# Block 0's first FFN work placed in the last attention step, and SBUF laid out anew

### What is the reference?

```python
probs = jax.nn.softmax(logits + causal_mask, axis=-1)          # 16 heads of 8
L = jnp.eye(s) - jnp.tril(probs, -1)
A = jax.scipy.linalg.solve_triangular(L, diagonal(probs)[..., None] * v, lower=True)
...
x = x + ga * (attn_output @ Wd.T + bd)
h = _layernorm(x) * (1 + cb) + sb
q = h @ Wq.T                                                   # queries
sim = einsum('pbthn,hkpn->pbthk', q, keys)                     # similarities, 2 x 4 heads x 128 keys
sx, ix = top_k(sim[0], 8); sy, iy = top_k(sim[1], 8)           # best keys
scores, pk = top_k(all_sums_of(sx, sy), 8)                     # selection, 8 of 64
w = silu(einsum('btd,bthkd->bthk', h, down[indices])) * softmax(scores)   # expert gates
mlp = (silu(h @ Wg.T) * (h @ Wu.T)) @ Wd.T                     # dense half
x = x + gb * (mlp + einsum('bthk,bthkd->btd', w, up[indices]))
```

### What does the change do?

Block 0's attention output is computed from slot FRONT on, where FRONT is the first slot of the last attention step (its rows were solved many steps earlier). Copy, transpose, product, norm, queries and similarities stand at chosen slots of that step on each engine; VectorE takes the best keys and the first part of the selection before the last inverse. The expert gates and gates 0 and 1 stand on TensorE behind the last sums and ahead of the last solve. Queries no longer wait for the gates. Similarities of block 0 go to PSUM buffers 2 and 0 instead of those that the sums use. The down table is loaded behind the last scores as before, the up table only behind the last solved rows, and block 0's `x` rows at the start of the last step. The tiles of both halves have a new order in SBUF, with 56 words left unused, so that what is now written early lies over tiles no longer in use.

```diff
...
+        FRONT = first[STEPS - 1]
+
+        def alike_pair(i, c):
+
+            return pair(c) if i else pb[2 - 2 * (c % 2)]
...
             for s_ in range(STEPS):
+                if s_ + 1 == STEPS:
+                    sp.wait_ge(s["e_lg"], chunk_at[first[s_]])
+                    for b in range(B):
+                        sp.dma_start(xs[:, b, 0:1, :], x[b, 0:P].rearrange("(i p) d -> p i d", p=P)).then_inc(s["xa_ld"], 16)
...
             sp.dma_start(down_s[:, :, :], dT_d).then_inc(s["tab_ld"], 16)
-            sp.dma_start(up_s[:, :, :], up.rearrange("(c p) d -> p c d", p=P)).then_inc(s["tab_ld"], 16)
...
+            sp.wait_ge(s["acur"], 8 * STEPS)
+            sp.dma_start(up_s[:, :, :], up.rearrange("(c p) d -> p c d", p=P)).then_inc(s["up_ld"], 16)
...
@@ ScalarE, in the loop over slots g_
                 shifted_queries(jobs_at[2 * g_ + 1])
+                if g_ == FRONT + 1:
+                    a.wait_ge(s["e_lg"], chunk_at[FRONT])
+                    attention_copied(0)
+                if g_ == FRONT + 2:
+                    attention_turned(0)
+                if g_ == FRONT + 7:
+                    root(0)
+                if g_ == FRONT + 11:
+                    normed_turned(0)
+                if g_ in (FRONT + 12, FRONT + 13):
+                    queries(0, (0, 1) if g_ == FRONT + 12 else (2, 3))
...
-            turn_attention(0)
-            turn_normed(0)
-            gates(0, (0, 1))
+            gates(0, (0,))
+            expert_gates(0)
+            gates(0, (1,))
             solved(STEPS - 1, 0)
             gates(0, (2, 3))
             right_rows(STEPS - 1, 1)
-            queries(0)
             solved(STEPS - 1, 1)
             right_rows(STEPS - 1, 2)
             solved(STEPS - 1, 2)
+            indices_spread(0)
+            exponentials(0)
             right_rows(STEPS - 1, 3)
             solved(STEPS - 1, 3)
-            indices_spread(0)
-            exponentials(0)
-
-            expert_gates(0)
...
@@ TensorE, in the loop over slots g_
                 for k in jobs_at[2 * g_ + 1]:
                     max_job(k)
+                if g_ == FRONT + 2:
+                    attention_transposed(0)
+                if g_ == FRONT + 3:
+                    attention_out(0)
+                if g_ == FRONT + 10:
+                    turn_normed(0)
+                if g_ in (FRONT + 12, FRONT + 13):
+                    queries(0, (0, 1) if g_ == FRONT + 12 else (2, 3))
+                if g_ in (FRONT + 15, FRONT + 16, FRONT + 22, FRONT + 24):
+                    next(alike)
...
-            attention_out(0)
-            turn_normed(0)
             pe.wait_ge(s["exp_done"], CHUNKS)
             pe.wait_ge(s["r_evac"], 2 * STEPS)
-            gates(0, (0, 1))
+            gates(0, (0,))
+            pe.wait_ge(s["tab_ld"], 16)
+            expert_gates(0)
+            pe.wait_ge(s["su_sb"], NCH)
+            gates(0, (1,))
             multiply_inverse(STEPS - 1, 0)
             gates(0, (2, 3))
             add_known(STEPS - 1, 1)
-            queries(0)
             multiply_inverse(STEPS - 1, 1)
-            alike = similarities(0)
-            next(alike)
-            next(alike)
             add_known(STEPS - 1, 2)
-            next(alike)
             multiply_inverse(STEPS - 1, 2)
-            next(alike)
+            pe.wait_ge(s["rT_sb"], 2 * STEPS)
+            pe.wait_ge(s["act"], 4)
+            dense_half(0)
             add_known(STEPS - 1, 3)
-            run(alike)
-            pe.wait_ge(s["rT_sb"], 2 * STEPS)
-            dense_half(0)
             multiply_inverse(STEPS - 1, 3)
-            pe.wait_ge(s["tab_ld"], 32)
-            expert_gates(0)
+            attention_transposed(1)
             attention_out(1)
+            pe.wait_ge(s["up_ld"], 16)
...
@@ VectorE
+                if g_ == FRONT + 5:
+                    attention_out(0)
+                if g_ == FRONT + 10:
+                    normed(0)
+            run(best_keys(0))
+            rest = selection(0)
+            next(rest)
             begin_inverse(STEPS - 1)
-            attention_out(0)
-            normed(0)
             run(inverse(STEPS - 1))
             turn_inverse(STEPS - 1)
+            v.wait_ge(s["acc_done"], 3 * (STEPS - 1))
+            lk(V.tensor_copy(iotap[:, :, :], cst[:, C_IOTA:C_IOTA + TOPK].unsqueeze(2).broadcast_to([P, TOPK, B * RH * TOPK])))
             gates(0)
-            run(best_keys(0))
-            lk(V.tensor_copy(iotap[:, :, :], cst[:, C_IOTA:C_IOTA + TOPK].unsqueeze(2).broadcast_to([P, TOPK, B * RH * TOPK])))
-            run(selection(0))
+            run(rest)
             v.wait_ge(s["acur"], 8 * STEPS)
```

More of the change, by code:

```diff
@@ L29 @@
 NOPS = 2 * (NB - 1)
+OVER_KEYS = 56
 BIG = -1.0e30
@@ L114, in adaln_block @@
             "rdb_ready", "xb_ready", "zb_ready", "pool_link", "rn_ready", "ones_set", "z_ready", "px_done", "acur", "acc_done", "rr_ready",
-            "xa_ld", "xr_ld", "tab_ld",
+            "xa_ld", "xr_ld", "tab_ld", "up_ld",
             "ac_ready", "at_ps", "at_sb", "y_ps", "h2_ready", "var2", "sd2", "h2T_ps", "h2T_sb", "gu_ps", "sg", "act",
@@ L147, in adaln_block @@
         kall = sb("kall", [P, B, G2, S], BF16, at=att)
+        qa = sb("qa", [P, 2, 2, G2, P], BF16, at=att)
+        mx = sb("mx", [P, G2, P], BF16, at=att)
         ldg = sb("ldg", [P, B, NI, H], at=att)
@@ L150, in adaln_block @@
         maskb = sb("maskb", [P, P], BF16, at=att)
-        mx = sb("mx", [P, G2, P], BF16, at=att)
-        qa = sb("qa", [P, 2, 2, G2, P], BF16, at=att)
         prep = ExitStack()
@@ L178, in adaln_block @@
         prep.close()
-        qm = sb("qm", [P, 2, 2, G2, P], BF16, at=att)
+        et = sb("et", [P, 2, 8, P], at=att)
         ed = sb("ed", [P, 4, G2, 2, P], at=att)
-        et = sb("et", [P, 2, 8, P], at=att)
         mraw = sb("mraw", [P, 2, 2, G2, 2], at=att)
@@ L195, in adaln_block @@
         vt = sb("vt", [P, 2 * H, NB], at=att)
+        qm = sb("qm", [P, 2, 2, G2, P], BF16, at=att)
         att.close()
         ffn = ctx
+        su = sb("su", [P, NCH, B, P], at=ffn)
         xs = sb("xs", [P, B, NI, D], at=ffn)
-        h2 = sb("h2", [P, B, D], at=ffn)
         h2T = sb("h2T", [P, B, P], at=ffn)
@@ L207, in adaln_block @@
         sg = sb("sgt", [P, 2, 512], at=ffn)
-        qT = sb("qT", [P, 4, B, P], at=ffn)
         sv = sb("sv", [P, 2, B, RH, TOPK], at=ffn)
@@ L213, in adaln_block @@
         pos = sb("pos", [P, B * RH, TOPK], U32, at=ffn)
+        wsub = sb("wsub", [P, B * RH, TOPK], at=ffn)
+        grid = sb("grid", [P, B * RH * TOPK * TOPK], at=ffn)
         pab = sb("pab", [P, 2, B * RH * TOPK], U32, at=ffn)
-        pabf = sb("pabf", [P, 2, B * RH * TOPK], BF16, at=ffn)
+        wsum = sb("wsum", [P, B * RH], at=ffn)
+        wrs = sb("wrs", [P, B * RH], at=ffn)
+        over_keys = sb("over_keys", [P, OVER_KEYS], U32, at=ffn)
+        qT = sb("qT", [P, 4, B, P], at=ffn)
+        h2 = sb("h2", [P, B, D], at=ffn)
         ivr = sb("ivr", [P, 2, TOPK, B * RH * TOPK], BF16, at=ffn)
@@ L218, in adaln_block @@
         iotap = sb("iotap", [P, TOPK, B * RH * TOPK], BF16, at=ffn)
-        wsub = sb("wsub", [P, B * RH, TOPK], at=ffn)
+        pabf = sb("pabf", [P, 2, B * RH * TOPK], BF16, at=ffn)
         wex = sb("wex", [P, B * RH, TOPK], at=ffn)
-        wsum = sb("wsum", [P, B * RH], at=ffn)
-        wrs = sb("wrs", [P, B * RH], at=ffn)
         lastk = sb("lastk", [P, B * PICKS], at=ffn)
@@ L231, in adaln_block @@
         iotac = sb("iotac", [P, NCH, P // NT], BF16, at=ffn)
-        grid = sb("grid", [P, B * RH * TOPK * TOPK], at=ffn)
-        down_s = sb("down_s", [P, NCH, D], at=ffn)
         up_s = sb("up_s", [P, NCH, D], at=ffn)
@@ L238, in adaln_block @@
         hoty = sb("hoty", [P, 2, NT, NKEY], BF16, at=ffn)
-        su = sb("su", [P, NCH, B, P], at=ffn)
+        down_s = sb("down_s", [P, NCH, D], at=ffn)
         tf = sg[:, 0, :].rearrange("p (b d) -> p b d", b=B)
@@ L555, in _ @@
             sp.wait_ge(s["e_lg"], CHUNKS)
-            for b in range(B):
-                sp.dma_start(xs[:, b, 0:1, :], x[b, 0:P].rearrange("(i p) d -> p i d", p=P)).then_inc(s["xa_ld"], 16)
             sp.wait_ge(s["dT_st"], 16)
             sp.dma_start(down_s[:, :, :], dT_d).then_inc(s["tab_ld"], 16)
-            sp.dma_start(up_s[:, :, :], up.rearrange("(c p) d -> p c d", p=P)).then_inc(s["tab_ld"], 16)
             for b in range(B):
                 sp.dma_start(xs[:, b, 1:NI, :], x[b, P:S].rearrange("(i p) d -> p i d", p=P)).then_inc(s["xr_ld"], 16)
+            sp.wait_ge(s["acur"], 8 * STEPS)
+            sp.dma_start(up_s[:, :, :], up.rearrange("(c p) d -> p c d", p=P)).then_inc(s["up_ld"], 16)
             for i in range(NI):
@@ L753, in rows_solved, with attention_copied, attention_turned, turn_attention @@
                         right_rows(ss, (k + 1) // 2)
-            def turn_attention(i):
+            def attention_copied(i):
```

(37 more changed lines are left out.)

### What does the profiler show before the change?

How to read it: one execution, slowest core, us unless ns; L and a number is a source line. 1 busy time by engine, 2 the same in 40 slices (tenths; PEclk the granted TensorE clock), 3 DMA queues, 4 the chain that set the end, 5 groups by cost and what they waited for, 6 DMA issues and landing times.

```text
span 1873.0 us, 50189 instructions
## 1 busy us (share of the span) xinstructions
PE 1476.9 (79%) x22026; PEld 993.9 (53%) x22056; DVE 1459.0 (78%) x3522; ACT 659.9 (35%) x1007; POOL 137.0 (7%) x137
## 2 busy tenths in 40 slices
PE   6875777878878878888787875697878788878876
PEld 5542555545555555455454453474756565665656
DVE  4655876878768887877987526889898888989896
ACT  3422232333534454445455541313232322223230
POOL 2001111110110011011010110000000000000000
PEclk9867666676967697779888656897979798889888
DMA  7455577322302312212302220000000000000000
GB/s 176 112 145 92 96 114 89 67 66 64 69 12 67 58 53 25 58 34 45 58 3 59 59 91 2 1 2 6 2 6 1 7 7 1 7 1 7 1 7 7
DMA packets 131727, 83.01 MB, mean 44 GB/s; under 512 B 102578, under 2 KB 120116, under 8 KB 127028
## 3 DMA queue, kind: packets, MB, share of 16 engines
q1 hardware_dynamic: 131508, 79.80, 20.8%
HBM read 31.54 MB, written 46.14 MB: 41 GB/s over the span
## 4 chain that ended last, share of the span: by engine, by line
PE 45%; DVE 39%; ACT 7%; issue 5%; DMA 1%; SPq 1%; POOL 1%; DVEq 0%; ACTq 0%; POOLq 0%
DVE mraw L1394 10%; DVE tb L1437 7%; DVE zb L1442 6%; PE pb L1133 5%; PE pb L1158 4%; PE pb L1046 4%; PE pb L1025 3%; PE pb L1147 3%; PE pb L1058 3%; PE pb L988 2%; DVE iv L1495 2%; ACT et L710 2%; PE pb L971 2%; DVE r L1571 2%; DVE sv L1488 2%
## 5 line engine op out<-in xcount | busy, mean ns | idle before, releaser
L1394 DVE TENSOR_REDUCE mraw<-pb 128x2 f32<-128x1024 f32 (+3 forms) x304 | 351.8, 1165 | 142.1 <-PE pb L976 106.5
L710 ACT ACTIVATE et<-pb 128x1024 f32<-128x1024 f32 x224 | 229.4, 1024 | 150.8 <-PE pb L988 149.6
L1437 DVE TENSOR_TENSOR tb<-cst,zb 128x31 f32<-128x31 f32 (+15 forms) x496 | 192.9, 389 | 28.1 <-POOL cst L593 15.1
L1442 DVE TENSOR_TENSOR zb<-zb,tb 128x31 f32<-128x31 f32 (+15 forms) x496 | 176.9, 357 | 13.7
L1147 PE MATMUL pb<-r,hoty 128*128 128x64 bf16 x3072 | 129.0, 210 | 67.5 <-DVE r L1571 55.9
L971 PE MATMUL pb<-kall,qa 64*128 64x512 bf16 (+3 forms) x768 | 140.2, 405 | 53.1 <-DVE mraw L1394 52.0
L1025 PE MATMUL pb<-et,a_all 128*9 128x128 f32 x3584 | 175.0, 325 | 1.0 <-ACT rts L723 0.5
L988 PE MATMUL pb<-qm,kall 64*128 64x128 bf16 x2304 | 137.9, 251 | 40.4 <-ACT ed L710 17.7
L1147 PEld LDWEIGHTS pb<-r,hoty 128*128 128x128 bf16 x3072 | 122.6, 110 | 78.9 <-DVE r L1571 58.3
L1133 PE MATMUL pb<-h2T,down_s 128*128 128x512 f32 x256 | 131.8, 669 | 28.6 <-ACT su L796 28.6
L988 PEld LDWEIGHTS pb<-qm,kall 64*128 64x128 bf16 x2304 | 82.5, 107 | 105.3 <-issue 35.0
(11 more groups left out here) (191 smaller groups left out, 2226.2 us busy)
## 6 DMA issues: line engine op xcount, KB each, us to landing
ed_d<-ed SPq DMA_DIRECT2D x32, 1024.0 KB, 4.6
cst<-ed_d SPq DMA_DIRECT2D x128, 64.0 KB, 5.1
qs_d<-qkp SPq DMA_DIRECT2D x48, 128.0 KB
qa<-qs_d SPq DMA_DIRECT2D x32, 192.0 KB, 4.0
ks_d<-qkp SPq DMA_DIRECT2D x24, 128.0 KB
kall<-ks_d SPq DMA_DIRECT2D x4, 576.0 KB
xin<-L_attn_hidden_states SPq DMA_DIRECT2D x4, 512.0 KB, 10.2
out<-xs SPq DMA_DIRECT2D x8, 256.0 KB, 2.3
```

Source lines behind the costliest of these rows:

```text
L710: nc.scalar.activation(dst, src, ACT.Exp, scale=SCALE).then_inc(s["exp_done"], 1)
L1394: V.reduce_max(mraw[:, bb, :, g0:g0 + count, c0 // 512], unit_bank(k)[:, :].rearrange("p (e n) -> p e n", e=2)[:, :, 0:count * w].rearrang ...
L1437: V.tensor_tensor(tb[:, 0:u, 0:w], xb[:, par, j:j + 1, u:].broadcast_to([P, u, w]), zb[:, par, 0:u, j:j + 1].broadcast_to([P, u, w]), ALU. ...
L1442: V.tensor_tensor(zb[:, par, 0:u, u:], zb[:, par, 0:u, u:], tb[:, 0:u, 0:w], ALU.add).then_inc(s["dve"], 1)
```

### What were the times without the change?

| what | before |
|---|---|
| time, median of 3 (range) | 1875.02 us (1873.43 to 1878.03) |
| the profiled execution: its time, its span | 1874.76 us, 1873.0 us |
| mean granted TensorE clock, share of full | 0.795 |
| TensorE busy | 1476.9 us (79%) |
| VectorE busy | 1459.0 us (78%) |
| ScalarE busy | 659.9 us (35%) |
| GpSimd busy | 137.0 us (7%) |
| chain that ended last | TensorE 45%, VectorE 39%, ScalarE 7% |

### What did the forecast say?

The prediction took the time around the change as one chain: TensorE limits the last attention step, then it waits on VectorE. Saving 29 us behind the reciprocal less 17 us of longer step gave 12 us: 1863 us, range 1848 to 1875.

### Did it help?

Change in run time: -1.2%.

The kernel after took 1850.14 us (median; 1844.80 to 1856.28) against 1875.51 us for the kernel before on the same chip. The ratio is 0.9877, with a 95% interval of 0.9839 to 0.9915: about 25 us, or 1.2%, less.

The account below looks back on a forecast made before the run.

Parts of the forecast that it names:

- The saving behind the reciprocal: From last inverse's reciprocal to first FFN spread: 66 us instead of 99.8, 34 us saved, of which 29 us were taken.
- Gates, substitution and dense half: Behind the last inverse: gates 2 and 3, substitution and dense half were to take about 28 us.
- The expert gates: Beside the inverse: 28 matmuls, 14.41 us at a high clock, about 29 us at half; outlasting it by up to 9 us.
- the 5 us set aside: Behind the reciprocal: 29 us taken as saved instead of 34, as expert gates might outlast the inverse at the low clock.
- the load of the up table: At the end of the stretch before the first spread: about 9 us, started only behind the last solved rows.
- the lengthening of the last attention step: Last attention step: about 20 us of added TensorE work against under 6 us free, plus waits; taken as 17 us longer.
- The wait for the norm: Last attention step: TensorE's in-order queue waits for VectorE's norm, counted within the 17 us of lengthening; no size of its own.
- The sum: Whole kernel: 29 us saved behind the reciprocal against 17 us of longer last step, leaving 12 us.
- The rival of 1883 us: In-order waits and low clock lengthen the last step by 30 us, saving only 22 us; any slower outcome had chance 0.11.

### Why was the prediction right in its direction and low in its size?

The main cause of the gain is the tail, the stretch from the last inverse's reciprocal to the first spread of the FFN: it fell from 99.8 to 68.7 us, since VectorE's norm and best keys went into time in which VectorE had stood idle, and TensorE's expert gates into the time in which it had waited for VectorE's inverse. With the expert gates alone put back, the tail was 80.5 us and the kernel took 1864.99 us. With similarities, best keys and selection put back too, the tail was 92.4 us and the kernel took 1877.6 us, 1.0033 of before (0.9996 to 1.0070). So of the 31.1 us, output, norm and queries gave 7.5 us, similarities, best keys and selection (with the place of the dense half) 11.8 us, and the expert gates 11.8 us. The last of these kernels still has the new order in SBUF and the new loads, so the gain does not come from those.

The time of 1850.14 us lies in the stated range of 1848 to 1875 us, near its fast end, while the forecast itself was 1863 us.

- **The saving behind the reciprocal.** The prediction took 29 us and the traces show 31.1 us. Within it, the inverse was put at 28.8 us from the reciprocal and took 32.1 us, since GpSimd's copies now run beside its first products; with those copies held back it took 29.8 us. Gates, substitution and dense half, put at about 28 us, took 26.5 us. The expert gates, priced from a row with 28 of their 32 matmuls, all ran in 15.6 us at a granted clock of 0.93 and did not outlast the inverse, so the 5 us set aside for that were not needed. That the sum came so near is partly luck, since these misses went against each other.
- **What sets the end of that stretch.** The prediction named the load of the up table, about 9 us behind the last solved rows. The spread did start 10.0 us behind them (1169.6 to 1179.63), but the load took 6.6 us from issue to landing and so was there by about 1176.3 us; the DMA moved nothing more from 1176 us on. The one-hot products ended at 1179.53 us, 0.1 us ahead of the spread, and the same 0.1 us stands between them in two more profiles, with the norm's transposes two slots later and with GpSimd's copies held. VectorE's list came last, after it had waited 7.5 us for ScalarE's copy of the indices. The number was near, the reason was another.
- **The step that failed: the lengthening of the last attention step, put at 17 us, was 9.1 us.** The added work was sized well (about 20 us forecast, 18.2 us measured). The prediction set it against under 6 us of free time, as if the rest of the step kept its pace. It did not: the step's own matmuls fell from 65.4 to 53.2 us, with a granted clock of 0.75 against 0.62, while idle time grew by 3.1 us. A second profile of the kernel before gave 76.8 us at 0.60, so the low clock there was not one odd execution. With unused matmuls in the shapes of queries and similarities added to the kernel before, 10.45 us of them, the time stayed at 1.0001 of before (0.9978 to 1.0024) and the step's clock was 0.70. So 10.45 us of such work cost no time that these runs can tell from nothing. What makes the clock rise stays open. It rose there some 7 us before the first added matmul, and in the last 30 us of that step it was 0.50, as low as without them. It was 0.69 to 0.84 in the last 30 us only of the four kernels that have block 0's similarities and best keys in the step, and 0.50 to 0.56 in the four profiles without.
- **The wait for the norm.** The prediction counted TensorE's wait for VectorE's norm as a cost of the step; it was 3.3 us. With the norm's transposes, the queries and the first similarities two slots later, that wait was gone, the step took 75.4 us at a clock of 0.85, and the kernel took 1839.40 us, 0.9806 of before (0.9740 to 0.9871), an interval that still overlaps with that of the kernel after. Whether the wait or the new places made the step shorter is not shown: in the run with GpSimd's copies held, the wait was 1.4 us and the step took 84.5 us all the same.
- **The sum.** 29 - 17 = 12 us were forecast and 31.1 - 9.1 = 22.0 us came in these two stretches of the profiled executions. The other 5.7 us of their difference lie elsewhere. The 3.6 us ahead of the last step are no more than what one kernel differs by: the second profile of the kernel before reached that mark 8.2 us sooner than the first. The 2.1 us behind the first spread come back: that rest took 665.7 to 666.0 us in the three profiles with the expert gates beside the inverse and 667.5 to 667.8 us in the five others. Why is not shown.

The rival of 1883 us had waits and a low clock lengthen the last step by 30 us and only 22 us saved behind it. That did not come: the step grew by 9.1 us at a clock of 0.75. A part of it was real: output, norm and queries by themselves lengthened the step by 8.2 us, more than the 7.5 us that they saved behind it.

### What carries over to other kernels?

Look for the stretch in which each engine in turn waits for the other, and move whole stages into the other's idle time; here output, norm and queries by themselves paid nothing, but best keys could only follow them there, and best keys and expert gates brought the gain. Do not price work added to a busy TensorE stretch at its own length alone: read the granted clock of that stretch, take a second profile, and bound the term from both sides. Where an in-order engine gets a step of another's chain into its list, try it one or two slots later, where the input is ready; here that went with a step about 9 us shorter in one profile.

### What did the runs show of the hardware?

**The clock in a busy stretch.** TensorE's granted clock stayed at or near its lower level, 1.2 GHz, in a stretch with hardly any idle time. Busy time in the last 30 us of the last step: of the kernel before, of the kernel before with unused wide matmuls added, of the kernel after, and of the kernel after with the norm's transposes, queries and first similarities two slots later:

```profile
1075.40:1105.40 30.00, 27.33 (x648) 20.20 (x648) 0.00 (x1) 15.03 (x26) 0.00 (x0) 0.56 0.14 45
1082.21:1112.21 30.00, 28.73 (x590) 21.60 (x588) 0.00 (x0) 12.90 (x23) 0.00 (x0) 0.50 0.14 46
1080.94:1110.94 30.00, 26.56 (x692) 20.61 (x682) 14.87 (x99) 15.47 (x27) 0.00 (x0) 0.70 0.19 59
1072.35:1102.35 30.00, 25.80 (x792) 20.53 (x792) 16.05 (x108) 17.01 (x29) 0.00 (x0) 0.84 0.27 63
```

TensorE was busy for 28.73 of 30 us at 0.50 of full in the second row, and had more idle time where the clock was higher. The order proves no cause, since the same work takes longer at a low clock. The Trainium skill, in "TensorE: Matmul & The Clock Gate", part 1, knows the two levels of 1.2 and 2.4 GHz and says that sustained activity releases the lower one. The two levels agree with these traces: the granted clock was 0.50 of full in the second row and 1.00 while the queries of the kernel before ran (1153.15 to 1156.95 us). The release by activity doesn't fit the first two rows, and the measurement decides.

**VectorE beside GpSimd.** Products of VectorE with two SBUF operands took 0.96 and 1.05 us while GpSimd copied in SBUF, and 0.25 us each without it. The Trainium skill, in "SBUF — State Buffer", section "SBUF: two separate sides", says that such a VectorE operation and a GpSimd operation that reads SBUF shut each other out for the whole instruction. This case agrees: 2.3 us of the inverse came back when the copies were held until it was done. Before the change the copies ended at 1113.54 us, ahead of the inverse's first product at 1118.21 us, so bringing the inverse forward made the collision.
